# Layer 0 attention: first-pass chunks issued in wide-and-narrow pairs of the two head halves

### What is the reference?

```python
def _L0_attn_ref(x, Wq, Wk, Wv, Wo):
    ...
    dot = jnp.einsum('bqhd,bkhd->bhqk', q, k)
    causal = jnp.tril(jnp.ones((t, t), dtype=bool))
    dot = jnp.where(causal[None, None], dot, -jnp.inf)
    attn = jax.nn.softmax(dot, axis=-1)
    out = jnp.einsum('bhqk,bkhd->bqhd', attn, v).reshape(b, t, h * d)
    return out @ Wo
```

### What does the change do?

The wide chunks (512 keys) and narrow chunks (128 to 384) alternate as before, but each wide chunk is followed by the narrow one of the other half p. The edges of the steps and of their parts are rounded down to even numbers, so that the two of a pair are always issued one behind the other. The 24 chunks of the first six steps were spread 5, 4, 3, 1, 5, 6 and become 4, 4, 4, 0, 6, 6. Those of the last six were 5, 5, 6, 4, 2, 2 and become 4, 6, 6, 4, 2, 2. In a step of four the five parts hold 0, 0, 2, 0, 2 chunks, in one of six 0, 2, 0, 2, 2, in one of two 0, 0, 0, 0, 2. VectorE reduces the chunks in the new order. The number, the widths and the banks of the chunks stay.

```diff
@@ -758,7 +758,9 @@
                 wide = [c for c in all_of if c[4] == TILE]
                 narrow = [c for c in all_of if c[4] < TILE]
                 assert len(wide) == len(narrow)
-                return [c for pair in zip(wide, narrow) for c in pair]
+                other = [narrow[i ^ 1] for i in range(len(narrow))]
+                assert all(c[0] != d[0] for c, d in zip(wide, other))
+                return [c for pair in zip(wide, other) for c in pair]
 
             CHUNKS = chunks_of(0) + chunks_of(1)
             NC = len(CHUNKS)
@@ -774,7 +776,9 @@
             for first in (0, NS // 2):
                 total = sum(work[first:first + NS // 2])
                 edges = [HALFC * sum(work[first:first + i]) // total for i in range(NS // 2 + 1)]
-                cuts += [[lo + i * (hi - lo) // PARTS for i in range(PARTS + 1)] for lo, hi in zip(edges, edges[1:])]
+                edges = [e // 2 * 2 for e in edges]
+                cuts += [[lo + i * (hi - lo) // PARTS // 2 * 2 for i in range(PARTS + 1)]
+                         for lo, hi in zip(edges, edges[1:])]
             DVE_STEPS = 6
```

### What did one profiled run look like?

How to read it: one execution, slowest core, us unless ns; L and a number is a source line. 1 busy time by engine, 2 the same in 40 slices (tenths; PEclk the granted TensorE clock), 3 DMA queues, 4 the chain that set the end, 5 groups by cost and what they waited for, 6 DMA issues and landing times. The chain is left out here.

```text
span 1260.0 us, 27383 instructions
## 1 busy us (share of the span) xinstructions
PE 1048.3 (83%) x8696; PEld 686.6 (54%) x8696; DVE 812.2 (64%) x2404; ACT 684.3 (54%) x1180; POOL 346.9 (28%) x444
## 2 busy tenths in 40 slices
PE   4765899998999899998669999738778878999765
PEld 3544234443434343433269999726556657999622
DVE  3655989887999799895057887448754333434157
ACT  0551066665666566667557877414434437787321
POOL 3002137720000000000005565511137712666500
PEclk9877589998999899999879999958889998999988
DMA  3685453332123211300167766250032205656051
GB/s 94 205 272 143 131 160 99 111 102 66 48 66 99 52 45 44 105 3 3 36 182 209 215 193 192 66 134 1 4 123 72 73 21 170 187 171 170 28 150 50
DMA packets 155477, 135.36 MB, mean 107 GB/s; under 512 B 27155, under 2 KB 136060, under 8 KB 155354
## 3 DMA queue, kind: packets, MB, share of 16 engines
q1 hardware_dynamic: 142164, 103.89, 29.5%
q0 software_dynamic: 11680, 29.36, 6.9%
q10 hardware_dynamic: 1510, 0.49, 0.2%
HBM read 82.74 MB, written 47.94 MB: 104 GB/s over the span
## 5 line engine op out<-in xcount | busy, mean ns | idle before, releaser
L1005 ACT ACTIVATE probs<-ps 128x1024 f32<-128x1024 f32 (+3 forms) x384 | 290.8, 812 | 196.4 <-PE ps L914 142.8
L1032 DVE CUSTOM_DVE_ANT_0 masked<-ps,strip_q 128x384 bf16<-128x384 f32 (+3 forms) x512 | 233.1, 485 | 30.9 <-PE ps L877 26.9
L877 PE MATMUL ps<-ks,qs 48*128 48x512 bf16 (+3 forms) x768 | 231.7, 349 | 16.4 <-DVE maxima L1032 7.0
L1175 POOL DMA_INDIRECT y_rows<-y,places x156 | 165.8, 1063 | 127.5 <-DVE y L1219 80.6
L1035 DVE TENSOR_REDUCE maxima<-ps 128x1 f32<-128x512 f32 x256 | 176.4, 689 | 23.7 <-PE ps L877 21.5
L930 PE MATMUL ps<-probs,vs 128*32 128x256 f32 (+3 forms) x2048 | 180.0, 427 | 0.3 <-ACT o_sb L995 0.3
L877 PEld LDWEIGHTS ps<-ks,qs 48*128 48x128 bf16 x768 | 64.1, 94 | 186.8 <-DVE maxima L1035 56.4
L904 PE MATMUL ps<-qs,ks 51*128 51x512 bf16 (+3 forms) x768 | 149.8, 337 | 13.0 <-ACT probs L1005 6.5
L666 POOL DMA_INDIRECT x_slots<-XN,slot_of x128 | 125.5, 980 | 60.1 <-issue 37.5
L654 POOL DMA_DIRECT2D x_slots<-blank x6 | 9.1, 1545 | 280.3 <-PE ps L930 135.7
L1996 PE MATMUL ps<-ATT,hid 128*128 x624 | 73.1, 275 | 1.4 <-DVE y L1219 1.4
(11 more groups left out here) (242 smaller groups left out, 1803.0 us busy)
## 6 DMA issues: line engine op xcount, KB each, us to landing
x_slots<-blank POOLq DMA_DIRECT2D x6, 1872.0 KB, 13.4
w<-in_L_ffn_w_dram SPq DMA_DIRECT2D x86, 128.0 KB, 4.3
xs<-x_slots SPq DMA_DIRECT2D x38, 288.0 KB
wg<-in_L_ffn_wg_dram SPq DMA_DIRECT2D x39, 256.0 KB
u<-in_L_ffn_w_dram SPq DMA_DIRECT2D x39, 256.0 KB
v_padded<-vpad SPq DMA_DIRECT2D x8, 1024.0 KB
vs<-v_padded SPq DMA_DIRECT2D x16, 512.0 KB
picked<-y_rows SPq DMA_DIRECT2D x32, 256.0 KB, 5.8
```

The costliest lines, as they stand in the source:

```text
L877: pe.matmul(ps[:, bank, 0:w], qs[g][rows, a, qb * P:(qb + 1) * P], ks[g][rows, a, kt * TILE:kt * TILE + w], start=True, stop=True).then_in ...
L1005: act.activation(probs[:, s % 2, 2 * pair:2 * pair + 2, 0:w], ps[:, 2 + 2 * (k % 2):4 + 2 * (k % 2), 0:w], ACT.Exp)\
L1032: dve.tensor_tensor_reduce(masked[:, BANKS.index(bank), 0:w], ps[:, bank, 0:w], strip_q[:, TILE - w:], 1.0, NEG, ALU.add, ALU.max, accum_o ...
L1175: pool.indirect_dma_start(y_rows[layer], bass.IndirectOffsetOnAxis(ap=places[:, s % PLACES, j:j + 1], axis=0), y[:, s % 2, j, :], None, bo ...
```

### How fast was the old version?

| | |
|---|---|
| median of 3 runs | 1265.86 us |
| profiled execution, own time | 1262.13 us |
| its span | 1260.0 us |
| TensorE (PE) busy | 1048.3 us (83%) |
| VectorE (DVE) busy | 812.2 us (64%) |
| ScalarE (ACT) busy | 684.3 us (54%) |
| DVE, masked chunk reductions (L1032) | 233.1 us, x512, mean 485 ns |
| DVE, unmasked chunk reductions (L1035) | 176.4 us, x256, mean 689 ns |
| PE, first-pass matmuls (L877) | 231.7 us, x768, mean 349 ns |
| PE, value matmuls (L930) | 180.0 us, x2048, mean 427 ns |

### What was predicted before the run?

TensorE and VectorE were both taken to limit, with about 35 us of waits open to the change. Relief of -15 us and bunching of +6 us gave -9 us: 1257 us, between 1240 and 1278.

### What happened to the run time?

Change in run time: +1.3%.

The changed kernel takes 1280.58 us, the median of 4 runs (1276.95 to 1283.43), beside 1264.07 us for the kernel before in the same comparison. The ratio is 1.0127 with a 95% interval of 1.0108 to 1.0146: slower by 1.3%. The profiled execution has a span of 1281.3 us, 21.3 us more than before.

The account below looks back on a forecast made before the run.

Parts of the forecast that it names:

- What limits the stage: Where the change acts, TensorE and VectorE both limit: busy 57.15 and 53.79 of 60 us, ScalarE only 39.09.
- The relief of TensorE: A narrow chunk of the other half runs beside the wide one; 15 of 35 us of VectorE's waits go.
- The bunching: Empty parts ahead of pairs and a step without a chunk add 0.4 us in each of 16 units, 6 us.
- The sum of -9 us: TensorE's relief and the added bunching together, -15 + 6 = -9 us, for a predicted time of 1257 us.
- The strongest way to the other side: Three banks can't carry VectorE over empty parts: 1 us more idle per unit, nothing won, about 1280 us; slower 0.28.

### Why was the prediction wrong?

The change makes the kernel slower because rounding the first pass to even edges takes chunks from between the pieces of the second pass, and what VectorE has left in the three PSUM banks doesn't last through the stretches without a chunk. What costs is the rounding inside the steps: a unit of 48 chunks at the full granted clock took 28.70 us before and 29.78 us after, and 28.75 us with the pairs' order and even steps but the chunks spread singly inside a step. The even edges alone, without the new order, took 1291.25 us beside 1262.81 us for the kernel before. The main cause is the hand-over between two engines that are both nearly full, not TensorE's own work: with VectorE's reductions cut to 128 columns, the changed kernel took 1221.4 us and the kernel before 1227.3 us, so the sign turned round.

- **What limits the stage** was said rightly: TensorE busy 57.15 us of 60 and VectorE 53.79, with the rest of VectorE's time lost to waits for chunks. The Trainium skill, "TensorEngine Tiling (Array Packing)", PSUM Bottleneck, says that tiling makes TensorE faster but not the emptying of PSUM. Here the trace agrees: a narrow chunk of 256 columns vanished beside the wide one (0.39 us for the two), and VectorE's reductions stayed 0.48 and 0.69 us long.
- **The relief of TensorE was put at -15 us.** This term was too large. The new order with the old, uneven edges took 1263.36 us beside 1262.81 us: nothing. Where the even edges put the chunks of a pair behind one another it is worth 11.4 us of stage, 492.2 us with both chunks of one half and 480.8 us with two halves. So the overlap is real, but it can be had only together with the bunching that makes it necessary, and it pays part of that back. The prediction booked it as a gain over the kernel before, where it was not to be had: with the old edges the new order left the stage at 463.1 us. In the trace of before, single chunks run beside the scores (a chunk from 299.84 us for 0.39 us, scores from 299.85 us for 0.28 us); that this is what leaves the order alone nothing to win is likely and not shown.
- **The bunching was put at +6 us.** This is the step that failed, and the main cause of the loss: the even edges alone lengthened the stage from 463.1 to 492.2 us, 29.1 us. I counted one place, the step without a chunk, at 0.4 us a unit, because VectorE already waited 0.46 us there. That wait stood one step earlier, and for the one chunk of the emptied step VectorE had waited 0.18 us. After the change it waited 0.45 us there, and 0.73, 0.59 and 0.46 us ahead of the first chunk of steps of four and of two, which I had put at nothing. With the new order and only the steps made even, the empty one among them, and the parts left as they were, a unit at the full clock took 28.75 us, 0.05 us more than before; the parts inside the steps make up the other 1.03 of 1.08 us. (That kernel as a whole took 1269.65 us, and its stage was 7.6 us longer than before, but 7.5 us of this lie in four units in which the granted clock fell for a time from 1.00 to 0.50.) In a step of four, no chunk stands before the first part of the values, and the timeline shows what that does. TensorE stands still for 0.19 us at the second chunk of a pair, then computes the next scores with no chunk among them, and VectorE idles 0.49 us till the next pair arrives. A unit's waits of VectorE for a chunk grew from 2.17 to 3.73 us.
- **The sum of -9 us** fell with both terms. By stages it is 29.1 - 11.4 = 17.7 us, and the medians differ by 1280.58 - 1264.07 = 16.5 us.
- **The strongest way to the other side** was the right one: three banks can't carry VectorE over the empty parts, 1 us more of its idle time in each unit, about 1280 us. VectorE's waits for chunks rose from 41.1 to 61.9 us in 400, 20.8 us or some 1.5 us in each unit of 30 us. The unit itself grew by less, 1.08 us, about the 1 us that was named. What that version left out is that TensorE is held too. Its chunk matmuls waited 35.0 us for a bank, where the largest such waits of before were 5.1 and 4.2 us. The range ended at 1278 us, short of it.

Of the loss inside the steps about half is due to four chunks that stand in a row in the steps of six: with these spread, two at a time, a unit at the full clock took 29.2 us instead of 29.78. This rests on one trace, for the time's ratio to the kernel before, 1.0107 (1.0053 to 1.0161), can't be told from the 1.0127 of the change. Two things stay open. No kernel with more than three banks was run, so how much of the loss a fourth would take away is not known. And it is not shown why the granted clock fell for short times in the two kernels that spread the chunks inside the even steps.

### What carries over to other kernels?

Where a producer and a consumer are both about 90% busy or more and share three buffers, the even spacing of the hand-overs can be worth more than a cheaper producer: here 11.4 us of overlap was bought with 29.1 us of worse spacing. Before a change groups work, count how long the producer's program runs without feeding the consumer, and compare it with what the full buffers hold, at every gap and not at the emptiest one alone. And when both directions of waiting grow together while no engine gets busier, look at the spacing; making the consumer light for one run tells it from a cost of the producer. Last, before a small rest of the loss is given to a cause, compare stretches of the same work at the same granted clock: here 7.6 us that seemed to belong to the uneven steps were a lower clock.

### What did the runs show of the hardware?

Two matmuls that read different halves of the partitions ran beside each other almost whole: 512 and 256 columns together took 0.39 us, 512 alone 0.38 us, while 512 and 256 columns of the same half took 0.49 us. The Trainium skill, "TensorE: Matmul & The Clock Gate", Part 3: Packing small matmuls — row/col tiling, says that matmuls at different tile positions run in the array at the same time; the trace agrees.

In the kernel with even steps and mostly single chunks in the parts, the granted clock fell from 1.00 to 0.50 for about 10 us, twice, while TensorE was at work: 5.77 us busy in 6. The two units that the first stretch touched took 30.19 and 31.02 us instead of 28.75, 3.7 us more, and the two at the second 30.10 and 31.22, 3.8 us more.

Where TensorE issues nothing but chunks, ahead of the first unit, the pairs change nothing at all. These are the starts of the first chunk's reduction and of the 72nd's, in the kernel before and then in the changed one:

```profile
122.17 0.69 DVE L1032 CUSTOM_DVE_ANT_0 masked<-ps,strip_q 128x512 bf16<-128x512 f32 x1 [4.81 <-PE ps L877]
...
157.92 0.56 DVE L1032 CUSTOM_DVE_ANT_0 masked<-ps,strip_q 128x384 bf16<-128x384 f32 x1
```

```profile
124.46 0.69 DVE L1036 CUSTOM_DVE_ANT_0 masked<-ps,strip_q 128x512 bf16<-128x512 f32 x1 [4.82 <-PE ps L881]
...
160.20 0.56 DVE L1036 CUSTOM_DVE_ANT_0 masked<-ps,strip_q 128x384 bf16<-128x384 f32 x1
```

That is 35.75 and 35.74 us, at a mean granted clock of 0.54 and 0.53 and with VectorE busy for 34.8 us in both: with the consumer as the only limit, the overlap of the producer is worth nothing.
